# The broadcast bias of C stored twice side by side, as the source of an accumulating DMA over two tiles

## The edit

The tile `bCb` of 128 by 512 floats becomes `bC2` of 128 by 2 by 512. Two broadcast loads fill it in place of one, and the count on `wc_loaded` goes from two loads to three where TensorE waits for W_C and where GpSimd waits before its first accumulating DMA. Source and destination of that DMA are given as one row of 1024 floats (4 KB) in each partition, with no repeated dimension. What is added, and the number of such DMAs, 64, stay.

```diff
-        bCb = sb("bCb", [P, DM])
+        bC2 = sb("bC2", [P, 2, DM])
...
-                    pe.wait_ge(wc_loaded, 2 * 16)
+                    pe.wait_ge(wc_loaded, 3 * 16)
...
                     if t6 == 1:
-                        pool.wait_ge(wc_loaded, 2 * 16)
+                        pool.wait_ge(wc_loaded, 3 * 16)
                     pair = dx[:, t6 % DXS - 1:t6 % DXS + 1, :]
-                    pool.dma_start(pair, bCb.rearrange("p (a d) -> p a d", a=1).broadcast_to([P, 2, DM]),
+                    pool.dma_start(pair.rearrange("p a d -> p (a d)"), bC2.rearrange("p a d -> p (a d)"),
                                    accum_op=ALU.add).then_inc(biased[t6 // 2 % 2], 16)
...
-            sp.dma_start(bCb[:, :], row(bC)).then_inc(wc_loaded, 16)
+            for n in range(2):
+                sp.dma_start(bC2[:, n, :], row(bC)).then_inc(wc_loaded, 16)
```

## The computation

```python
def layernorm(x, eps=1e-5):
    m = mean(x, -1); v = var(x, -1)
    return (x - m) / sqrt(v + eps)

def attn(x):                       # x: (2, 8192, 512) float32
    xn = layernorm(x) * ln_w + ln_b
    alpha = sigmoid(xn @ W_alpha.T + W_alpha_b)
    u = xn @ W_B.T + W_B_b
    h = scan(h_t = alpha_t * h_(t-1) + u_t)          # over the 8192 steps
    return h @ W_C.T + W_C_b + D * x

def ffn(x):
    xh = x @ H                     # Hadamard matrix, 512 x 512, scaled
    xq = round_to_4_bits(xh, scale of the row)
    return xq @ ternary(weight).T

x = x + layernorm(attn(layernorm(x)))
x = x + layernorm(ffn(layernorm(x)))
```

## Where the time went without the edit

| what | value |
|---|---|
| median of three runs | 1270.69 us (1270.12 to 1276.01) |
| profiled execution, its own time | 1274.1 us |
| its span | 1272.3 us |
| mean granted TensorE clock | 0.979 |
| TensorE busy | 1196.1 us (94%) |
| VectorE busy | 1149.3 us (90%) |
| ScalarE busy | 1110.9 us (87%) |
| GpSimd busy | 1111.7 us (87%) |
| DMA packets, bytes | 399020, 191.39 MB |

### One profiled run, no edit

The page is one execution under the profiler, slowest core; times in us unless marked ns, Lnnn a source line. Parts: engine busy times, 40 slices in busy tenths (PEclk is TensorE's granted clock), DMA queues, the critical chain, the costliest instruction groups (busy, mean ns, idle before and its releaser), DMA issues.

```text
span 1272.3 us, 22325 instructions
## 1 busy us (share of the span) xinstructions
PE 1196.1 (94%) x6249; PEld 573.7 (45%) x6249; DVE 1149.3 (90%) x3129; ACT 1110.9 (87%) x1840; POOL 1111.7 (87%) x1249
## 2 busy tenths in 40 slices
PE   1998999999999999999999999999999999999963
PEld 1444444444444444444444444444444444444431
DVE  5677999999999999999999999999999999998886
ACT  4868999999999989999899999998999999898853
POOL 4788999899999989999999899999989999998862
PEclk8999999999999999999999999999999999999975
DMA  8355887788788877887887888888878877886443
GB/s 259 83 91 92 158 170 151 157 156 159 156 164 158 155 153 158 169 151 159 157 166 152 158 158 158 157 166 151 157 158 155 170 150 162 156 160 136 100 107 84
DMA packets 399020, 191.39 MB, mean 150 GB/s; under 512 B 347056, under 2 KB 347184, under 8 KB 398896
## 3 DMA queue, kind: packets, MB, share of 16 engines
q1 hardware_dynamic: 381488, 156.41, 59.4%
q0 software_dynamic: 17408, 33.56, 16.3%
HBM read 38.90 MB, written 33.55 MB: 57 GB/s over the span
## 4 chain that ended last, share of the span: by engine, by line
DVE 30%; POOL 25%; PE 25%; issue 10%; DMA 6%; ACT 2%; SPq 1%; POOLq 0%; DVEq 0%; ACTq 0%
PE AL L540 7%; PE UU L540 7%; PE YY L557 7%; POOL dx L846 4%; POOL rs L816 4%; DMA qT<-q 3%; POOL dx L853 3%; DVE FF L399 3%; POOL rs_y L861 3%; DVE st_f L416 3%; DVE YY L387 3%; PE FF L569 2%; DVE z L379 2%; DVE xt L453 2%; POOL WC_raw L842 2%
## 5 line engine op out<-in xcount | busy, mean ns | idle before, releaser
L557 PE MATMUL YY<-WCT,hT 128*128 128x512 f16 x1536 | 357.3, 383 | 0.0
L540 PE MATMUL AL<-nT,WaT 128*128 128x512 f16 x1536 | 352.4, 379 | 0.0
L540 PE MATMUL UU<-nT,WBT 128*128 128x512 f16 x1512 | 348.4, 380 | 3.0 <-DVE hf L370 1.9
L540 PEld LDWEIGHTS AL<-nT,WaT 128*128 128x128 f16 x1536 | 150.3, 98 | 181.2
L540 PEld LDWEIGHTS UU<-nT,WBT 128*128 128x128 f16 x1512 | 147.9, 98 | 182.3 <-issue 3.5
L816 POOL TENSOR_TENSOR rs<-ve,pw 128x4 f32<-128x4 f32 x142 | 169.5, 1194 | 58.0 <-DVE ve L446 51.0
L557 PEld LDWEIGHTS YY<-WCT,hT 128*128 128x128 f16 x1536 | 146.3, 99 | 155.2 <-issue 6.0
L857 POOL TENSOR_TENSOR hT<-hf,hT 128x512 f16<-128x512 f32 x128 | 178.9, 1398 | 7.8 <-ACT hT L721 7.8
L824 POOL TENSOR_TENSOR n<-n 128x512 f16<-128x512 f32 x128 | 173.7, 1357 | 13.2 <-ACT n L745 11.0
L846 POOL TENSOR_TENSOR dx<-dx,Dbc 128x512 f32<-128x512 f32 x128 | 163.0, 1273 | 0.0
L370 DVE TENSOR_TENSOR_SCAN hf<-al,hf,UU 128x512 f32<-128x512 f32 x120 | 152.5, 1271 | 0.1
(11 more groups left out here) (138 smaller groups left out, 2255.9 us busy)
## 6 DMA issues: line engine op xcount, KB each, us to landing
xt<-in_L_attn_x_dram SPq DMA_DIRECT2D x128, 256.0 KB, 3.3
dx<-bCb POOLq DMA_DIRECT2D x64, 512.0 KB, 5.6
out_dram<-ob SPq DMA_DIRECT2D x128, 256.0 KB, 3.4
nT<-n SPq DMA_TRANSPOSE x128, 3.1
zT<-z SPq DMA_TRANSPOSE x128, 3.4
qT<-q SPq DMA_TRANSPOSE x128, 4.2
hf<-in_L_attn_W_B_w_dram SPq DMA_DIRECT2D x4, 256.0 KB, 5.4
hf<-in_L_attn_W_alpha_w_dram SPq DMA_DIRECT2D x4, 256.0 KB, 6.0
```

The lines of the kernel that those rows point to most:

```text
L540: last = nc.tensor.matmul(bk[:, :], WT[:, wh, c, (a % G) * P:(a % G + 1) * P], nT[:, i_par, nh, c, :], start=p == 0 and c == 0, stop=p == ...
L557: last = nc.tensor.matmul(YY[n % 2][:, :], hT[:, par, hh, c, i * P:(i + 1) * P], WCT[:, wh, c, :], start=c == 0 and hh == 0 and wh == 0, s ...
```

## On the chip

About level: a run takes 0.41% less time than it did.

With 20 runs of each kernel on the same chips, the changed kernel takes 1269.78 us (1265.73 to 1270.89) and the kernel before 1274.03 us (1270.12 to 1278.42). The ratio is 0.9959, with a 95% interval from 0.9950 to 0.9969: a small gain of 0.4%. The ratio is estimated from all of the runs and not from the two medians, whose quotient is 0.9967. The 1270.69 us from which the prediction started was the median of three runs; over 20 runs the same kernel lies 3.3 us higher.

The account below looks back on a forecast made before the run. The prediction took TensorE to bound the steady stretch, with GpSimd's saving hidden behind it. From 1270.7 us it subtracted 1 to 2 us of TensorE's q waits, giving about 1269.5 us, range 1262 to 1277 us.

Parts of the forecast that it names:

- TensorE bounds the steady stretch, and GpSimd has room: From 500 to 1100 us, TensorE was taken as the bound, busy 595.3 of 600 us; GpSimd only 553.
- The waits of GpSimd for VectorE, 25.8 us: Waits ahead of GpSimd's power operation, 200 to 1100 us; counted as room that would grow as the issue shortened.
- Half of the issue goes, 40 us in all, hidden behind TensorE: GpSimd's 64 issues of 1241 ns, 79 us: halving them frees 40 us, hidden because GpSimd then waits longer for VectorE.
- The landing has no waiter: The accumulating DMA lands after 5.6 us; VectorE needs the pair four beats later, more than 30 us.
- the prediction's own term for the transposes: Less DMA traffic lands the q transposes earlier; 1 to 2 us of TensorE's 8.8 us of q waits was counted on.
- Bytes stay, so the queue's share falls only if larger rows move faster: On the DMA engines, the accumulating DMA's queue keeps its bytes; its 16.3% share can only fall if larger rows move faster.
- The second load of the bias is nothing on the path: At the start, the second bias load adds about 0.5 us of issue; W_C is used much later, so no cost.
- The way to the other side: 4 KB rows delay transposes; q stalls grow from 9 to some 30, costing 10 us: 1281 us; slower side 0.15.

## Review

### Why the prediction was right in its time and only half right in its reasons

**The main cause.** The gain of 0.41% (ratio 0.9959, 0.9950 to 0.9969) comes from GpSimd's time in the beat of the accumulating DMA. Cut into half as many rows, the DMA's issue takes 927 ns instead of 1241. In the kernel before, the loop over GpSimd and VectorE through that issue needed 18.23 us for a pair of tiles, where TensorE needs 18.16 (twice 9.08). The changed kernel runs at 18.16. Two kernels with the 4 KB rows kept show it. With 0.34 us of memset put behind the DMA, the pace was 18.23 again and the ratio to the kernel before 0.9993 (0.9978 to 1.0009); with 0.27 us of memset it was 18.15 and 0.9964 (0.9952 to 0.9977). A third agrees but decides less: with the 2 KB rows kept and about 0.3 us of GpSimd's multiplication by D cut in the beat of the DMA, the pace was 18.16 and the ratio 0.9974 (0.9964 to 0.9984). There the DMA also started 0.28 us earlier, and the transposes that TensorE waits for landed sooner. A smaller part of the gain lies on the DMA engines, as the point on the landing says.

**"TensorE bounds the steady stretch, and GpSimd has room."** This step failed. TensorE was busy for 99% of it, but the chain of waits in the kernel before has VectorE at 30% and GpSimd at 25% beside TensorE's 25%, and long pieces of it hold no matmul. The two paces, 18.23 and 18.16 us for a pair of tiles, lay within 0.4% of each other, and the loop over GpSimd and VectorE was the slower one. The room on GpSimd was real in one beat and missing in the next: the same 0.31 us cut from GpSimd in the beat without the DMA changed nothing (0.9997, 0.9983 to 1.0010). The waits of GpSimd for VectorE, 25.8 us, were taken as slack; they are part of the loop, since VectorE waits in turn for GpSimd's other power operation, 10.3 us in 35 waits over the same stretch from 200 to 1100 us.

**"Half of the issue goes, 40 us in all, hidden behind TensorE."** The size was off: the issue fell by 314 ns, a quarter of it, 20 us in all. And it was not all hidden, as the first point shows. From the two row counts, 256 and 128, one can estimate 2.5 ns for a row (314 ns over 128) on top of some 613 ns that the rows do not touch. On this the Trainium skill, "DMA: Bandwidth & Descriptors", section "SWDGE vs HWDGE vs iDMA", says that for a DMA issued from GpSimd a program on GpSimd's own cores computes the descriptors. The trace fits it: GpSimd's subtraction into hT, the instruction behind the DMA, shows 1.62 us in its row before and 1.47 us after, and 1.16 us in the beats without the DMA.

**"The landing has no waiter."** Right for VectorE, which never waits for the pair. But the DMA engines are shared with the q transpose, the transposing DMA that brings the operand of TensorE's FF matmuls. The median landing of the accumulating DMA fell from 5.6 to 5.0 us, and in the stalls of the kernel before and after at the same places (225 and 228, 299 and 302, 703 and 704 us) the q transpose landed in 7.20, 6.7 and 6.88 us before and in 6.65, 6.27 and 6.17 after. This is the prediction's own term for the transposes, 1 to 2 us less of TensorE's waits for q. Those waits fell by 4.6 us, from 8.8 to 4.2, and at the seven stalls that both traces share, most of the fall is the earlier landing (4.2 us, against 0.65 us by which the transposes were issued sooner). Yet by itself the earlier landing saved little. The kernel with the 4 KB rows and the pace brought back to 18.23 us had the same earlier landings at these stalls, within 0.1 us in all, and came to 0.9993, with an interval that contains 1. Its one profiled execution shows 2.2 us less than the kernel before over 98 beats, of 5.8 in the full change. So the 4 KB rows at the slow pace, with the earlier landing, were worth 0.07% in the runs, which is not resolved from nothing; how the two parts act together at a stall stays open.

**"Bytes stay, so the queue's share falls only if larger rows move faster."** Right: the same 33.56 MB took 15.0% of the engines' time instead of 16.3%.

**"The second load of the bias is nothing on the path."** Small, but probably not nothing. With both loads and a gap between the copies, which brings back the rows of 2 KB, the kernel took 1275.69 us, ratio 1.0013 (1.0000 to 1.0026); so the load and the gap together cost between nothing and 0.26%. The issue grew about as forecast, from 0.54 to 1.01 us. What the prediction left out is the data: the first transposing DMA of the main loop is issued some 6 us behind these loads, and it landed after 5.6 to 6.0 us in the three kernels with one load and the accumulating DMA, and after 6.65 to 8.0 us in the four with two. VectorE's first scan starts at 42.9 to 43.0 us in the former and at 43.7 to 45.1 in the latter. That is 0.7 to 2 us in the fill, by one profiled execution of each; that the load is its cause was not tested alone.

**The way to the other side,** 4 KB rows that hold each engine longer and make the transposes later, did not come: they landed sooner.

**The time.** 1269.5 us was forecast and 1269.78 measured, but this closeness is partly luck. The start of the sum, 1270.69 us, was a median of three runs that lies 3.3 us under the median of 20. The gain itself was forecast as 1 to 2 us and is 4.3 by the medians.

### What to carry to other kernels

Where one engine is busy for 99% and the chain that ended last still gives it only a quarter, a second loop can bind beside it. Take the pace of each loop from the trace, period by period, and look at what the loop passes through in each beat; here a saving in the other beat of the same engine was worth nothing. When a pace lies within 0.4% of another, a test that gives time back must overshoot it: 0.27 us and 0.34 us gave opposite answers here. Where GpSimd's time is on the path, give a DMA that it issues as few rows as the layout allows, even at the price of a second copy of a small constant.

### What the runs showed that was not expected

- GpSimd's issue time went with the count of rows at the same 512 KB: 1241 ns with two rows of 2 KB in each partition, whether the source is repeated or stored with a gap, and 927 ns with one row of 4 KB.
- GpSimd's compute rows behind such a DMA are longer for some microseconds: the subtraction into hT 1.62 us and the power operation for y 1.02 us in the kernel before, against 1.16 and 0.56 in the beats without the DMA. A memset of 128 by 256 shows 624 ns in its row there, but the next instruction starts 0.27 us after it. Starts, not durations, give its cost. The Trainium skill, "Perfetto Trace Analysis", section "DMA Instruction — SWDGE (GPSIMD)", has the row of such a DMA end with the writing of its descriptors, not with the data. The trace agrees: 0.93 us in the row, 5.0 us to the landing.
- All nine q stalls of the changed kernel between 200 and 1100 us end 2.1 to 2.6 us after a packet of 16 KB of the instruction queue q8 began; in the kernel before, seven of nine end 2.2 to 3.2 us after one. With the accumulating DMA left out, q8 has the same 50 packets and the steady stretch has no stall. That both together make the stall was not tested.
